# Two-layer attention and GELU block: loading the exponentials' table ahead, and moving a norm and its followers by two rounds

**Trace summary.** How to read it: one execution, slowest core, us unless ns; L and a number is a source line. 1 busy time by engine, 2 the same in 40 slices (tenths; PEclk the granted TensorE clock), 3 DMA queues, 4 the chain that set the end, 5 groups by cost and what they waited for, 6 DMA issues and landing times.

```text
span 2160.8 us, 36526 instructions
## 1 busy us (share of the span) xinstructions
PE 1869.9 (87%) x12941; PEld 1395.4 (65%) x12941; DVE 1529.1 (71%) x3736; ACT 1186.4 (55%) x2717; POOL 984.6 (46%) x781
## 2 busy tenths in 40 slices
PE   5568999999984899899999999888899998998996
PEld 3444444444443587777777877767787777877776
DVE  2668888676756686867867768586776867768674
ACT  0545545534343656656566565665656566565662
POOL 0324454647473545334444444543545445454451
PEclk7669999999996899999999999999999999999999
DMA  4000000101212000000000001111101000010100
GB/s 141 28 27 28 1 25 11 42 25 42 89 54 88 8 21 22 19 12 24 21 17 19 12 25 35 51 51 28 33 16 30 27 27 26 18 30 25 29 19 23
DMA packets 83407, 68.58 MB, mean 32 GB/s; under 512 B 10853, under 2 KB 79509, under 8 KB 83225
## 3 DMA queue, kind: packets, MB, share of 16 engines
q1 hardware_dynamic: 83224, 66.25, 9.9%
HBM read 45.22 MB, written 16.81 MB: 29 GB/s over the span
## 4 chain that ended last, share of the span: by engine, by line
PE 32%; DVE 20%; ACT 8%; issue 7%; DMA 1%; POOL 1%; DVEq 0%; ACTq 0%; SPq 0%; POOLq 0%
ACT share_x L1383 4%; PE bank_A L260 3%; PE bank_A L262 3%; PE bank_A L261 3%; PE bank_P L260 3%; PE bank_A L1220 3%; DVE l_t L1563 2%; PE bank_O L1243 2%; PE bank_P L262 2%; DVE share_x L1579 2%; PE bank_P L261 2%; PE bank_T L1231 2%; DVE l_u_lo L1644 2%; PE bank_T L1210 2%; PE bank_T L260 1%
## 5 line engine op out<-in xcount | busy, mean ns | idle before, releaser
L1814 POOL TENSOR_TENSOR share_x<-share_x,l_rinv 128x512 f32<-128x512 f32 (+1 forms) x256 | 249.9, 997 | 343.0 <-DVE l_rinv L1587 342.7
L1802 POOL TENSOR_TENSOR l_t<-share_qk,l_tab 128x512 f32<-128x512 f32 x128 | 176.0, 1396 | 318.7 <-DVE l_ss L1545 313.3
L1383 ACT ACTIVATE share_x<-share_x,l_nb 128x256 f32<-128x256 f32 (+1 forms) x512 | 248.2, 487 | 80.6 <-DVE l_nb L1579 80.4
L260 PE MATMUL bank_A<-l_f_hi,l_w_hi 128*114 128x256 f32 (+1 forms) x768 | 220.0, 286 | 6.2 <-DVE l_f_lo L1624 5.0
L262 PE MATMUL bank_A<-l_f_hi,l_w_lo 128*114 128x256 f32 (+1 forms) x768 | 216.1, 281 | 0.0
L261 PE MATMUL bank_A<-l_f_lo,l_w_hi 128*114 128x256 f32 (+1 forms) x768 | 215.9, 281 | 0.0
L1579 DVE CUSTOM_DVE_ANT_0 share_x<-bank_A,share_scr 128x256 f32<-128x256 f32 (+1 forms) x512 | 177.2, 401 | 42.7 <-PE bank_A L1220 42.5
L645 ACT ACTIVATE pr<-ps_S 128x1024 f32<-128x1024 f32 x128 | 130.6, 1022 | 124.7 <-PE ps_S L539 124.0
L1644 DVE TENSOR_TENSOR l_u_lo<-l_up,l_u_hi 114x256 fp32r<-114x256 f32 (+1 forms) x192 | 196.8, 1031 | 0.1
L1231 PE MATMUL bank_T<-ident,share_x 128*128 128x128 f32 x960 | 150.5, 287 | 53.1 <-POOL share_x L1814 40.1
L760 DVE TENSOR_REDUCE mxr<-ps_M 128x2 f32<-128x1024 f32 x128 | 154.9, 1210 | 36.3 <-PE ps_M L550 35.6
(11 more groups left out here) (269 smaller groups left out, 5098.8 us busy)
## 6 DMA issues: line engine op xcount, KB each, us to landing
l_xs<-x_layers SPq DMA_DIRECT2D x64, 128.0 KB, 2.5
share_x<-in_x SPq DMA_DIRECT2D x8, 512.0 KB, 3.8
base_rows<-share_x SPq DMA_DIRECT2D x16, 256.0 KB, 2.1
x_layers<-share_x SPq DMA_DIRECT2D x16, 256.0 KB, 2.1
l_xs<-x_layers SPq DMA_DIRECT2D x64, 64.0 KB, 2.1
x_layers<-l_yb SPq DMA_DIRECT2D x32, 128.0 KB, 1.8
share_m<-base_rows SPq DMA_DIRECT2D x32, 128.0 KB, 2.7
out<-l_yb SPq DMA_DIRECT2D x32, 128.0 KB, 1.7
```

The costliest lines, as they stand in the source:

```text
L260: pe.matmul(out, a_hi, b_hi, start=(start and k == 0), stop=False)
L1383: eng.activation(row, row, ACT.Exp, bias=nb[:, R % SS, e:e + 1], scale=-1.0, accum_out=rsum[:, R % SS, e:e + 1]).then_inc(ex_ready, 1)
L1802: eng.tensor_tensor(dst[:, :, :, lo:lo + H2], src[:, :, :, hi:hi + H2], table[:, :, 1, lo:lo + H2].unsqueeze(2).to_broadcast([P, 2, LH, H2 ...
L1814: eng.tensor_tensor(row, row, rinv[:, R % SS, :].unsqueeze(2).to_broadcast([P, 2, P * windows(n)]), ALU.mult).then_inc(pn_ready, 1)
```

**Timings so far.**

| what | before |
|---|---|
| median of 3 runs | 2164.86 us (2164.37 to 2165.76) |
| profiled execution | 2162.62 us, span 2160.8 us |
| TensorE matmul busy | 1869.9 us (87%) |
| VectorE busy | 1529.1 us (71%) |
| ScalarE busy | 1186.4 us (55%) |
| GpSimd busy | 984.6 us (46%) |
| table loads just ahead of the layers' exponentials | 15 of 1.283 us |

**Task.**

```python
def _layer(x, wqkv, qs, ksc, wo, lg, lb, w1, b1, w2, b2):
    h = shift_token(x)
    q, k, v = to_heads(h @ wqkv)
    q = l2norm(q) * qs;  k = l2norm(k) * ksc
    q, k = rotary_xpos(q, k)
    o = local_attention(q, k, v)          # softmax over own and previous window
    x = x + o @ wo
    h = layer_norm(shift_token(x)) * lg + lb
    a, g = split(h @ w1 + b1)
    return x + (a * gelu(g)) @ w2 + b2
for l in range(2): x = _layer(x, ...)
```

**Patch.** ScalarE gets one exponential of one column at the end of a group's slots, where another group follows. VectorE's norms of a group's last two units go from round 1 to round 3, their rotations from rounds 3 and 5 to rounds 5 and 7. TensorE's transposes of the rotated rows, and ScalarE's copies of them, go from rounds 4 and 6 to rounds 6 and 8.

```diff
+        warm = sb("l_warm", [P, 1])
...
-                        if r in (4, 6):
-                            qk_transpose(first + 2 + (r - 4) // 2)
+                        if r in (6, 8):
+                            qk_transpose(first + 2 + (r - 6) // 2)
...
-                        if r in (4, 6):
-                            qk_out(first + 2 + (r - 4) // 2)
+                        if r in (6, 8):
+                            qk_out(first + 2 + (r - 6) // 2)
...
                 if g >= 0:
                     u_split(m0 + HC - 1)
+                    if ahead:
+                        eng.activation(warm[:, :], ident[:, 0:1], ACT.Exp)
...
-                        if r == 1:
+                        if r == 3:
                             norms(first // 2 + 1)
-                        if r in (3, 5):
-                            rotated(first + 2 + (r - 3) // 2)
+                        if r in (5, 7):
+                            rotated(first + 2 + (r - 5) // 2)
```

**After the run.** New time over old: 1.0061, so slower.

The changed kernel is slower: 2176.39 us (median of 6 runs, 2170.73 to 2177.92) against 2162.61 us (6 runs, 2157.89 to 2165.76), a ratio of 1.0061 with a 95% interval of 1.0044 to 1.0079. The profiled execution took 2177.89 us.

The account below looks back on a forecast made before the run. VectorE was taken to bound each group's head and TensorE the rest. Of 3.7 us TensorE idle per group about 1.9 returns, leaving 1.7 us in 15 groups, about 25 us: 2140 us, from 2122 to 2158.

Parts of the forecast that it names:

- The cause of the first wait: Group head: TensorE waits 2.03 us for the first normalized probabilities; a 1.28 us table load and the norms cover each other.
- The waits that come back: Of 3.7 us that TensorE idles per group, about 1.9 us returns as waits behind the norms and for the first rotation.
- what lies behind: Behind rounds 4 to 6: TensorE limits, busy 23.27 of 24 us; rotations fall mostly in slack of VectorE, busy 12.08 us.
- The strongest way to a slower time: Rotations in rounds 5 and 7 delay inverse sums, costing TensorE 2.4 us a group against 1.7 won: about 2175 us; slower 0.09.

**Why the prediction was wrong.**

The prediction was 2140 us, from 2122 to 2158, with a chance of 0.82 of a gain. Measured: 2176.39 us against 2162.61 us. The main cause is a wait for a PSUM bank in round 8. There the transposes of the last unit's rotated queries and keys, moved from round 6, fill both T banks directly ahead of the projection of the group's first unit, which needs one of them; and ScalarE empties that bank only behind the round's two exponentials. With the projection sent to an idle bank and nothing else altered, the changed kernel takes 2146.52 us, 0.64% under the kernel before, where the change as made is 0.61% over it. The same edit to the kernel before gives a ratio of 1.0007 (0.9995 to 1.0019).

**The cause of the first wait: right.** The prediction said that TensorE waits 2.03 us for the first probabilities, and that a table load of 1.28 us and the norms cover each other there. From the minima of round 0 to those of round 2 the kernel before takes 4.68 us on the mean; with the table loaded early and nothing moved it is 4.67 us (2161.56 us in all, against 2161.11 us), with the moves and no early load 3.67 us, and with both 2.45 us. The wait of 2.03 us is gone in the group read. The first four exponentials end 2.6 us after the start of the minima, where 2.5 us was forecast. On the table load, the Trainium skill (ScalarE: Activation LUTs, What ACT_TABLE_LOAD costs) gives about 1283 ns, and a drain of about 1380 ns with every switch of sets. The trace agrees with the load, at 1.28 us. The drain does not show, and the measurement decides: in the changed kernel the load starts at 1537.23, where the copy before it has just ended, and the next exponential starts at 1538.53.

**The waits that come back: mis-sized.** The prediction expected some 1.9 us of new waits per group, behind the norms and for the first rotation, and a net gain of 1.7 us. Mean idle time of TensorE per group, summed from its gaps over 50 ns:

| stretch, by minima | before | changed | changed, projection in an idle bank |
|---|---|---|---|
| rounds 2 to 4 | 2.29 | 0.22 | 0.22 |
| rounds 4 to 6 | 0.74 | 1.95 | 1.95 |
| rounds 6 to 8 | 0.42 | 1.41 | 1.40 |
| rounds 8 to 10 | 0.57 | 1.45 | 0.00 |

The 2.07 us saved first are paid back by 1.21 and 0.99 us in rounds 4 to 8. From round 2 to round 8 TensorE idles 3.58 us, as much as before (3.45 us), where the prediction left about half. The 1.3 us by which the changed kernel leads at round 8 are mostly work put off: the eight transposes (1.06 us) that used to lie ahead of it. The forecast had also taken its 2.03 us from one group for all: in the kernel before, TensorE waits 2.0 to 2.1 us ahead of the first probabilities in the last seven groups, and 0.7 to 1.0 us in the eight groups ahead of them. So the net saving of 1.7 us a group is not there in these rounds, with the idle bank neither (3.57 us); the idle time that the kernel with the idle bank saves lies in rounds 8 to 10, where the transposes now stand ahead of the projection and its own wait is gone.

**The step that failed: what lies behind.** The prediction said that the rotations would fall mostly where VectorE has its slack, and read that slack from VectorE's busy time. It did not follow the rotations to the transposes, and the transposes to their banks. TensorE's waits ahead of the projections' matmuls, all groups, before and then after (engine, us, times):

```profile
  DVE l_o_lo L1591: 9.1, 15
```

```profile
  ACT share_x L1373: 23.3, 16
```

Each line is the largest entry of its kernel. Before, the projection of a group's first unit waits 0.56 us in most groups for VectorE's split of its operand; after, 1.55 us in most groups for ScalarE's copy, and in every group some of it. The delay runs on: VectorE's residual sum waits for the projection (2.42 us), and the inverse sums of rounds 8 and 9 stand behind it. With an idle bank rounds 8 to 10 take 4.91 us per group in place of 6.87. Copying the queries out ahead of the exponentials, in the same bank, gives 5.43 us and 2156.27 us in all, 0.31% under the kernel before. The Trainium skill (Perfetto Trace Analysis, Optimization Strategy) says of the same gap repeating on the engine that should be full that it can mean too little SBUF or PSUM for the next tile. The trace agrees: the gap repeats in 16 groups, and goes with another PSUM bank.

**The strongest way to a slower time: right in number, not in mechanism.** It gave about 2175 us, if the rotations held up the inverse sums where TensorE has no slack. The loss does fall there. But with the rotations left in their new rounds and the projection in another bank the kernel is faster than before, so the late rotations do not make the loss. That the time came out near 2175 us is luck.

What is open: with the projection in the idle bank the changed kernel's rounds take 14.6 us less than those of the kernel before, and TensorE's idle time accounts for 6.8 us of that. No run isolates the rest. It is not the clock alone: in the eight groups whose rounds ran at the full granted clock in both profiles, the time outside TensorE's idle time is 0.2 to 0.7 us a group shorter.

**What to carry to other kernels.**

When work moves along one engine's program, follow it to every buffer that it fills, and list who else takes that buffer in the round where it lands and which instruction of which engine frees it: here a projection and two transposes met on two banks, and the release stood behind exponentials. Slack in an engine's busy time does not say that a transfer to it is free. Where two causes cover one wait, removing one can show nothing (with the early table load alone 2161.56 against 2161.11 us); remove both, and then look where the engine waits next.

**What was not expected of the hardware.**

After some of the new waits the granted TensorE clock falls. In another group of the changed kernel (that of 980 us), TensorE idled 1.55 us ahead of the projection. The stretch of rounds 8 to 10, the second row, reads 0.78 in the column of the clock (PEclk), and the one ahead of it 1.00:

```profile
core 0: us, PE busy (x) PEld busy (x) DVE busy (x) ACT busy (x) POOL busy (x), PEclk, DMA share, GB/s
980.20:997.70 17.50, 14.94 (x130) 11.48 (x128) 16.02 (x60) 12.62 (x41) 6.32 (x7) 1.00 0.13 43
997.70:1005.50 7.80, 6.25 (x47) 5.36 (x45) 1.72 (x12) 4.11 (x12) 4.52 (x5) 0.78 0.03 7
```

```profile
999.51 0.39 PE L260 MATMUL bank_T<-l_wo_hi,l_o_hi 128*128 128x256 f32 x1 [1.55 <-ACT share_x L1373]
...
1000.50 0.41 PE L262 MATMUL bank_T<-l_wo_hi,l_o_lo 128*128 128x256 f32 x1
```

The projection's matmuls take 0.41 us there, at the lower of the clock's two levels (1.2 GHz), where another group (that of 1540 us) kept 1.00 after the same wait and has 0.28 us. In three of the 16 groups the level fell in this place, and rounds 8 to 10 took 8.1 us there against 6.6 us in the others. It fell there in two groups of the changed kernel without the table load, where the projection waits as well, and in none of the other kernels. So a wait can cost more than its own length, and not in every group.

How long the lower level holds over all rounds does not follow from this wait alone. It was granted for 44.4 us in the changed kernel, 30.7 us with the projection in an idle bank and 41.0 us with the copies ahead of the exponentials, but also for 34.1 us in the kernel before and 47.8 us there with the projection in the idle bank, each in one profile. It was longest, 78.5 us, where norms and a rotation share a round and TensorE waits 3.12 us.
